# First expert weights of the last stage issued from SP's queue, behind its loads of slots, instead of from ACT's queue

## The chip, the cores and the metric

The kernel runs on 1 core of one Trainium2 chip. The metric is device time in microseconds of one execution, taken as the median of several executions; lower is better.

## What is computed

The reference is a stack of four blocks on x of 64 sequences by 128 tokens by 128 features. Each block adds a cross attention over a context of 120 tokens and a feed-forward part. Only the feed-forward part of the last block matters here: an attention over pairs of tokens across sequences, then a layer norm, a router and a mixture of 8 experts, of which each token takes the best two:

```python
probs = softmax(x @ router_weight); top_p, top_i = top_k(probs, 2)
# every (token, choice) goes to a slot of its expert, at most cap slots each
exp_in = padded_tokens.reshape(8, cap, 128)
act = gelu(einsum('ech,ehf->ecf', exp_in, moe_w1), approximate=False)
exp_out = einsum('ecf,efh->ech', act, moe_w2)
moe = zeros.at[padded_ids].add(exp_out * padded_probs)
return hidden_after_attn + moe
```

With 8192 tokens that is 16384 rows, each through a 128x512 first matrix, a GELU and a 512x128 second matrix of its own expert.

## The kernel before, in words

All engines run programs written out by hand, with waits on semaphores. The last stage is `moe()` on each compute engine, and the tail of the program of SP, which issues loads and stores only.

The 64 columns of tokens are handled in three parts of 16, 24 and 24 (`PART`). For each part DVE chooses the experts (`choose`), computes each row's slot (`place`) and writes the table of the expert of every 128-row block (`table`). POOL then deals the part's rows into the tensor `slots` in DRAM by indirect DMAs, two for each column (`deal`, line 2063). The slots are worked off in 38 groups of 512 rows (`NGR`); part 0 has groups 0 to 9, part 1 groups 10 to 23, part 2 groups 24 to 37 (`GROUP0` is 0, 10, 24).

For group g the steps are:

- SP loads the group's slots into one of four buffers (`slot_in`, line 551). It waits until PE and DVE are done with group g - 4, and at g = 0, 10 and 24 also until all rows of that part are dealt (`dealt0`, `dealt1`, `dealt2`).
- ACT loads the first matrices of the group's four blocks (`load_up`, lines 1258 and 1261: a register load, register arithmetic, four DMAs of 256 KB). The buffer `w1_sb` has room for two groups, so `load_up(g)` waits until PE's `up(g - 2)` is done. It is issued after ACT's GELUs of group g - 2.
- PE turns the slots (`turn`, line 967), DVE copies them (line 1903) and computes where each result goes (lines 1910 to 1917, `m_pick`), PE multiplies by the first matrices (`up`, line 976), ACT applies the GELU (line 1277), PE multiplies by the second matrices, which all stay on the chip (`down`, line 986), DVE weighs the result (line 1949, `m_y`), and POOL writes it back to the tensor `z` by four indirect DMAs (`hand_back`, line 2072).

PE works in the order `turn(g + 2)`, `up(g + 1)`, `down(g)`. DVE works in the order `turned(g + 2)`, other work, weighing of group g. There are five output buffers (`NOUT`), so the computing of places for a group waits until POOL's writes of five groups before have landed (`z_out`).

POOL's program is: 28 columns dealt, then `hand_back(g)` for each g. The other columns of part 1 are dealt after `hand_back(0)` to `hand_back(3)`, three a time (6 DMAs), those of part 2 after `hand_back(9)` to `hand_back(16)`, three a time.

Part 2 is normed, turned and routed between the groups: in the groups 2 to 7 PE also turns four of its columns (line 926) and computes their logits (line 933), DVE chooses in its turn 8, PE counts at group 9 (`scan`, lines 939 and 940), and DVE then places and writes the table (lines 1829 to 1878), ahead of its weighing of group 9.

SP's program has three more things between its loads of slots: after group 20 it loads the finished part 0 of `z` (2 MB), after group 31 it stores part 0 of the output, after group 34 it loads part 1 of `z` (3 MB).

Of the kernel before, what the change touches and what calls it, by code (L numbers as in the profile page):

```python
# [44 lines left out]
NE = 8  # L45
FF = 512
FC = FF // P
# [12 lines left out]
GROUP0 = tuple(sum(GROUPS[:c]) for c in range(3))  # L60
NGR = sum(GROUPS)
# [12 lines left out]
G0 = 2 * NE * FC  # L74


def build(nc, d, out):

    with ExitStack() as ctx:
        def sb(name, shape, dt=F32):  # L80
            return ctx.enter_context(nc.sbuf_tensor(name, shape, dt))
# [6 lines left out]
        w1_sb = sb("w1_sb", [P, NE, FF])  # L88
# [110 lines left out]
        expert_int = kv3[:, :, :].rearrange("p a n -> p (a n)")[:, 0:4 * NGR].bitcast(I32)  # L199
# [27 lines left out]
        S = {n: ctx.enter_context(nc.semaphore(n)) for n in names}  # L227
# [17 lines left out]
        def nth(name, s, i, k=1, n=1):  # L245

            return (USES[name].index(s) * NB + i) * n + k
# [37 lines left out]
        def at(tensor, i):  # L285

            if isinstance(i, int):
                return tensor[:, i, :]
            return tensor[:, bass.ds(i, 1), :].rearrange("p a n -> p (a n)")
# [26 lines left out]
        def part_of(g):  # L316
            return 0 if g < GROUP0[1] else 1 if g < GROUP0[2] else 2

        def fours(c):


            return range(PART0[c] // 4, (PART0[c] + PART[c]) // 4)
# [37 lines left out]
        def _(sp):  # L360
# [162 lines left out]
            by_group = slots.rearrange("(g j p) n -> g p j n", p=P, j=4)  # L523
            by_token = z.rearrange("(c p b) n -> c p b n", c=2, p=P)

            def load_z(first, last, sem):
                part = slice(first, last)
                sp.dma_start(h_all[:, part, :], by_token[0][:, part, :]).then_inc(S[sem], 16)  # L528
                sp.dma_start(xT_all[:, part, :], by_token[1][:, part, :]).then_inc(S[sem], 16)

            def handed_back(c):
                if c < 2:
                    sp.wait_ge(S["handed"], c + 1)
                else:
                    for b in range(NOUT):
                        sp.wait_ge(S[f"z_out{b}"], 64 * z_uses(b, NGR))
                sp.wait_ge(S["x_added"], PART0[c] + PART[c])

            def store_out(first, last):
                sp.wait_ge(S["x_final"], last // 4)  # L540
                part = slice(first, last)
                sp.dma_start(out[part].rearrange("b s n -> s b n"), x[:, part, :]).then_inc(S["out_done"], 16)

            for g in range(NGR):
                if g in GROUP0:
                    c = part_of(g)
                    sp.wait_ge(S[f"dealt{c}"], 2 * PART[c] * 16)
                if g >= NIN:
                    sp.wait_ge(S["m_T"], g - NIN + 1)
                    sp.wait_ge(S["m_pick"], 5 * (g - NIN + 1))  # L550
                sp.dma_start(slot_in[g % NIN], by_group[g]).then_inc(S[f"slot_in{g % NIN}"], 16)
                if g == GROUP0[1] + 10:
                    handed_back(0)
                    load_z(0, PART[0], "z_in0")
                if g == GROUP0[2] + 7:
                    store_out(0, PART[0])
                if g == GROUP0[2] + 10:
                    handed_back(1)
                    load_z(PART0[1], PART0[2], "z_in1")
            store_out(PART0[1], PART0[2])  # L560
            handed_back(2)
            for k in range(2):
                load_z(PART0[2] + 12 * k, PART0[2] + 12 * k + 12, f"z_in{2 + k}")
# [6 lines left out]
        def _(pe):  # L570
# [347 lines left out]
            def moe():  # L918
# [35 lines left out]
                def experts_of(g):  # L954


                    if g in GROUP0:
                        pe.wait_ge(S["tabled"], part_of(g) + 1)
                    _, offsets[g] = nc.values_load_multi_w_load_instructions(
                        offset_of[0:1, 4 * g:4 * g + 4], engines=[pe.engine], min_val=0, max_val=(NE - 1) * FF)  # L960
# [63 lines left out]
        def _(act):  # L1024
# [188 lines left out]
            def moe():  # L1213
                def factors(c):
                    part = slice(PART0[c], PART0[c] + PART[c])
                    act.wait_ge(S["sq_in"], 10 + c)
                    act.activation(t1[:, part], t1[:, part], ACT.Sqrt).then_inc(S["sq_out"], 1)

                def norm(c, t):
                    act.wait_ge(S["h_scaled"], c + 1)  # L1220
                    if t >= 2:
                        act.wait_ge(S["f_xn"], nth("f_xn", 13, 4 * t - 5))
                    for k in range(4):
                        i = 4 * t + k
                        act.activation(normed2[:, t % 2, k, :], at(h_all, i), ACT.Identity, bias=nmr[:, i:i + 1],  # L1225
                                       scale=rstd[:, i:i + 1]).then_inc(S["hn_ready"], 1)

                def copy(t, bank, dst, behind):


                    act.wait_ge(S["f_T"], nth("f_T", 13, 4 * t + 3))
                    if t >= behind:
                        act.wait_ge(S["f_lg"], 4 * (t - behind) + 4)
                    act.copy(dst, ps[:, bank, :]).then_inc(S["f_xT"], 4)

                def weigh(c):
                    part = slice(PART0[c], PART0[c] + PART[c])
                    act.wait_ge(S["route_act"], 2 * c + 1)
                    act.activation(t2[:, part], t2[:, part], ACT.Exp).then_inc(S["route_act"], 1)

                for c in range(2):
                    factors(c)
                    first, last = fours(c)[0], fours(c)[-1]
                    norm(c, first)
                    for t in fours(c):
                        if t < last:
                            norm(c, t + 1)
                        copy(t, t % 4, work[:, t % 4, :], 4)
                    weigh(c)

                def load_up(g):


                    if g in GROUP0:
                        act.wait_ge(S["tabled"], part_of(g) + 1)
                    if g >= 2:
                        act.wait_ge(S["f_up"], G0 + (g - 1) * FC)
                    _, experts = nc.values_load_multi_w_load_instructions(
                        expert_int[0:1, 4 * g:4 * g + 4], engines=[act.engine], min_val=0, max_val=NE - 1)
                    for r in range(4):  # L1260
                        act.dma_start(w1_sb[:, g % 2 * 4 + r, :],
                                      d["L3_W1"][bass.ds(experts[r], 1)].rearrange("a p f -> (a p) f")
                                      ).then_inc(S[f"up_in{g % 2}"], 16)

                late = fours(2)
                load_up(0)
                load_up(1)
                for g in range(NGR):
                    if g == 1:
                        factors(2)  # L1270
                    if 2 <= g < 8:
                        norm(2, late[g - 2])
                    if g >= 2:
                        act.wait_ge(S["f_down"], G0 // FC + g - 1)
                    for c in range(FC):
                        act.wait_ge(S["f_up"], G0 + g * FC + c + 1)
                        act.activation(hid[:, g % 2, c, :], ps[:, c, :], ACT.Gelu).then_inc(S["f_gelu"], 1)  # L1277
                    if g + 2 < NGR:
                        load_up(g + 2)
                    if 3 <= g < 9:  # L1280
                        copy(late[g - 3], 6, late_turned, 1)
                    if g == 10:
                        weigh(2)
# [24 lines left out]
            hidden_in()  # L1308
            attention(4)
            moe()  # L1310


# [869 lines left out]
```

## Time and profile before

| what | value |
|---|---|
| median of 3 runs | 2966.32 us (2960.86 to 2967.38) |
| the profiled execution | 2962.47 us, span 2960.6 us |
| PE busy | 2432.1 us, 82% |
| DVE busy | 2032.5 us, 69% |
| ACT busy | 1512.9 us, 51% |
| POOL busy | 729.7 us, 25% |

The span runs from the first to the last instruction; the profiled execution is one run of its own. The shares are means over many stages. The stage of the change is the last one, from about 2565 us to the end, some 13% of the span.

### The profile page before, as it was taken

How to read it: one execution, taken by the hardware profiler on the slowest of the kernel's cores; microseconds unless marked ns; L12 is line 12 of the kernel's file. 1: busy time of each engine (PE TensorE's matmuls, PEld its weight loads, DVE VectorE, ACT ScalarE, POOL GpSimd, SP SyncE). 2: the span in 40 equal slices, each digit the busy share in tenths (PEclk: the TensorE clock that was granted, in tenths of full speed). 3: DMA queues.
4: the chain of work that ended last, by engine and by line, in shares of the span. 5: the costliest groups of instructions: out<-in, count | busy, mean ns of one | idle time of the engine just before them, and what ended most of it. 6: DMA issues, size and time to landing. Idle time of an engine off the chain costs nothing. (4 is left out here: it accounts for less than half of the span.)

```text
span 2960.6 us, 124965 instructions
## 1 busy us (share of the span) xinstructions
PE 2432.1 (82%) x47651; PEld 1876.4 (63%) x47651; DVE 2032.5 (69%) x5655; ACT 1512.9 (51%) x3472; POOL 729.7 (25%) x991
## 2 busy tenths in 40 slices
PE   1999986599997999799989769996299994488795
PEld 1788865477773444577764357774277773488795
DVE  5777769688885777688872468887688885724233
ACT  3566655366663333566654246666555653332221
POOL 1344310244440000000000233331000000676753
PEclk9999996699998999899999879998599996699997
DMA  8334423222240000000000011111211112356574
GB/s 236 89 93 96 95 60 135 48 62 59 61 129 29 0 0 0 18 12 12 12 7 1 0 30 25 25 25 40 71 25 26 25 24 67 117 186 201 157 242 139
DMA packets 285430, 198.44 MB, mean 67 GB/s; under 512 B 138037, under 2 KB 246363, under 8 KB 284887
## 3 DMA queue, kind: packets, MB, share of 16 engines
q1 hardware_dynamic: 254422, 142.55, 18.7%
q10 hardware_dynamic: 21888, 39.86, 4.2%
q0 software_dynamic: 8960, 13.87, 1.4%
q8 instruction: 105, 1.72, 0.2%
q14 instruction: 55, 0.44, 0.0%
HBM read 145.16 MB, written 55.75 MB: 68 GB/s over the span
## 5 line engine op out<-in xcount | busy, mean ns | idle before, releaser
L1062 ACT ACTIVATE ex<-ps 120x1024 f32<-120x1024 f32 (+1 forms) x640 | 620.3, 1021 | 409.6 <-PE ps L650 409.6
L1460 DVE TENSOR_REDUCE negmax<-ps 128x8 f32<-128x960 f32 (+1 forms) x640 | 745.2, 1165 | 96.8 <-PE ps L609 86.8
L665 PE MATMUL ps<-ex,vpad 120*32 120x128 f32 (+1 forms) x10240 | 348.0, 276 | 40.0 <-issue 15.2
L644 PE MATMUL ps<-qk 32*120 32x128 f32 (+1 forms) x10240 | 364.8, 278 | 2.7 <-issue 2.7
L2016 POOL TENSOR_SCALAR h_all<-h_all 128x480 bf16<-128x480 int32 (+1 forms) x128 | 232.4, 1815 | 495.3 <-PE ps L650 375.5
L665 PEld LDWEIGHTS ps<-ex,vpad 120*32 120x32 f32 (+1 forms) x10240 | 269.2, 110 | 121.1 <-issue 120.9
L644 PEld LDWEIGHTS ps<-qk 32*120 32x120 f32 (+1 forms) x10240 | 318.1, 184 | 3.5 <-issue 3.3
L2063 POOL DMA_INDIRECT slots<-xw,slot_of x128 | 130.6, 1020 | 532.3 <-DVEq L1867 493.9
L1444 DVE SCALAR_TENSOR_TENSOR qk<-ps,cols,cpack 128x480 f32<-128x480 f32 (+1 forms) x320 | 228.6, 714 | 43.4 <-ACT qk L1045 43.4
L2024 POOL TENSOR_TENSOR x<-x,rows 128x128 f32 (+1 forms) x192 | 86.8, 454 | 603.7 <-DMA rows<-in_rows 318.0
L1277 ACT ACTIVATE ex<-ps 128x512 f32<-128x512 f32 x152 | 89.7, 597 | 219.7 <-PE ps L976 219.7
L1499 DVE RECIPROCAL rec<-ps 128x16 f32<-128x16 f32 x256 | 65.8, 257 | 195.0 <-PE ps L699 155.7
L683 PE MATMUL ps<-cpack,xn 128*128 128x128 f32 x320 | 91.3, 285 | 129.4 <-DMA xn<-u_dram 68.8
L1050 ACT COPY mT<-ps 128x128 bf16<-128x128 bf16 x320 | 84.9, 265 | 206.2 <-PE ps L617 206.1
L820 PE MATMUL ps<-h_all,xqT 128*128 128x512 f32 x384 | 184.1, 616 | 0.0
L986 PE MATMUL ps<-w_sb,ex 128*128 x1216 | 147.7, 282 | 23.6 <-DVE xqT L1949 10.1
L986 PEld LDWEIGHTS ps<-w_sb,ex 128*128 128x128 f32 x1216 | 143.8, 198 | 24.9 <-issue 24.9
L976 PE MATMUL ps<-qk,w_sb 128*128 128x128 f32 x1216 | 150.9, 286 | 9.7 <-issue 7.5
L976 PEld LDWEIGHTS ps<-qk,w_sb 128*128 128x128 f32 x1216 | 147.6, 202 | 10.5 <-issue 9.0
L674 PE MATMUL ps<-cpack,pv_sb 128*128 128x128 f32 x640 | 140.7, 302 | 4.8 <-ACT pv_sb L1058 4.8
L1370 DVE BATCH_NORM_STATS2 stats<-x (+1 forms) x512 | 131.9, 283 | 9.2 <-DMA x<-in_x 3.3
L650 PE MATMUL ps<-mT,selb 32*120 32x128 bf16 (+1 forms) x5120 | 134.0, 217 | 0.6 <-issue 0.5
(284 smaller groups left out, 4820.6 us busy)
## 6 DMA issues: line engine op xcount, KB each, us to landing
w_sb<-in_L_W ACTq DMA_DIRECT2D x152, 256.0 KB
h_all<-b_dram SPq DMA_DIRECT2D x256, 90.0 KB, 2.2
kv<-in_ctxT SPq DMA_DIRECT2D x256, 60.0 KB, 1.8
h_all<-in_mask SPq DMA_DIRECT2D x256, 60.0 KB, 1.9
slots<-xw SPq DMA_DIRECT2D x1, 10032.0 KB, 29.5
z<-xw SPq DMA_DIRECT2D x1, 8192.0 KB, 25.1
ffb<-slots SPq DMA_DIRECT2D x29, 264.0 KB, 3.4
b_dram<-h_all SPq DMA_DIRECT2D x64, 90.0 KB, 2.0
```

Source lines behind the costliest of these rows:

```text
L644: pe.matmul(bank(I, g)[:, k * P:(k + 1) * P], kblk[of, slot(I, 3), k * nk:(k + 1) * nk], qs[of, slot(I, 3), :], start=False, stop=False, s ...
L650: mm = pe.matmul(bank(I, g)[:, k * P:(k + 1) * P], selb[of, k, 0:nk], mT[of, slot(I, 3), :], start=False, stop=True, skip_group_check=True)
L665: mm = pe.matmul(pv_ps[of, b * P:(b + 1) * P], vpad[0:nk, j, 2 * k + b, of], ex[0:nk, j, h * P:(h + 1) * P], start=b == 0 and k == 0, stop ...
L674: mm = pe.transpose(tr_ps[:, b * P:(b + 1) * P], pv_sb[:, slot(I, 3), b * P:(b + 1) * P], ident)
L820: mm = pe.matmul(ps[:, j, :], xqT[:, j, tap:tap + P], wconv[:, tap, :], start=False, stop=tap == 2)
L976: mm = pe.matmul(ps[:, c, r * P:(r + 1) * P], w1_sb[:, g % 2 * 4 + r, c * P:(c + 1) * P], work[:, g % 4, r * P:(r + 1) * P], start=True, s ...
L986: mm = pe.matmul(ps[:, 4, r * P:(r + 1) * P], hid[:, g % 2, c, r * P:(r + 1) * P], w2_flat[:, bass.ds(offsets[g][r] + c * P, P)], start=c ...
L1062: act.activation(ex[0:nk, slot(I, 3), c * 1024:(c + 1) * 1024], pair_of(I, c)[0:nk].rearrange("p a n -> p (a n)"), ACT.Exp).then_inc(S["e_ ...
L1370: return dve.bn_stats(o, at(src, i))
L1444: dve.scalar_tensor_tensor(kblk[:, slot(I, 3), 0:HG * nk].rearrange("p (a n) -> p a n", a=HG), bc(front[:, 2 * P:2 * P + nk], HG), cols[:, ...
L1460: dve.tensor_reduce(negmax[:, slot(I, 3), 2 * HG * c:2 * HG * c + 2 * HG].rearrange("p (b a) -> p b a", b=2), pair_of(I, c)[:, :, 0:HG * n ...
L2016: pool.tensor_scalar(mask4[:, slot(I, 3), :, :].rearrange("p c n -> p (c n)"), raw[:, j, :, :].rearrange("p c n -> p (c n)"), 0.0, MASKED, ...
```

## The change

`load_up` moves from ACT's program to SP's. In the loop of SP over groups, `load_up(g - 3)` stands right behind the load of the slots of group g, for g of 3 and more; the last three follow after the loop. What `load_up` waits for (the table, and `up(g - 2)`), the buffers and the four DMAs stay as they are.

```diff
@@ SP's program
+            def load_up(g):
+                if g in GROUP0:
+                    sp.wait_ge(S["tabled"], part_of(g) + 1)
+                if g >= 2:
+                    sp.wait_ge(S["f_up"], G0 + (g - 1) * FC)
+                _, experts = nc.values_load_multi_w_load_instructions(
+                    expert_int[0:1, 4 * g:4 * g + 4], engines=[sp.engine], min_val=0, max_val=NE - 1)
+                for r in range(4):
+                    sp.dma_start(w1_sb[:, g % 2 * 4 + r, :],
+                                  d["L3_W1"][bass.ds(experts[r], 1)].rearrange("a p f -> (a p) f")
+                                  ).then_inc(S[f"up_in{g % 2}"], 16)
...
                 sp.dma_start(slot_in[g % NIN], by_group[g]).then_inc(S[f"slot_in{g % NIN}"], 16)
+                if g >= 3:
+                    load_up(g - 3)
                 if g == GROUP0[1] + 10:
...
+            for g in range(NGR - 3, NGR):
+                load_up(g)
             store_out(PART0[1], PART0[2])
@@ ACT's program
...
                 late = fours(2)
-                load_up(0)
-                load_up(1)
                 for g in range(NGR):
...
                         act.activation(hid[:, g % 2, c, :], ps[:, c, :], ACT.Gelu).then_inc(S["f_gelu"], 1)
-                    if g + 2 < NGR:
-                        load_up(g + 2)
```

On SP, around the load of the slots of group 10, the first of part 1, the program before reads as follows (`ffb` and `vpad` hold the four slot buffers; the third row stands for groups 4 to 6):

```order
L551 DMA ffb<-slots 128x4x132 x2
L551 DMA vpad<-slots 128x4x132
L551 DMA ffb<-slots 128x4x132 [waits m_pick,m_T] x3
L551 DMA vpad<-slots 128x4x132 [waits m_pick,m_T]
L551 DMA ffb<-slots 128x4x132 [waits m_pick,m_T] x2
L551 DMA ffb<-slots 128x4x132 [waits m_pick,m_T,dealt1]
L551 DMA vpad<-slots 128x4x132 [waits m_pick,m_T]
```

Loads of slots alone stand in a row there, and nothing else is queued behind the one that waits for `dealt1`.

The same place on SP now, from the load of slots of group 10 to that of group 11 (line 565 is the load of slots, 533 and 536 are `load_up(7)`):

```order
L565 DMA ffb<-slots 128x4x132 [waits m_pick,m_T,dealt1]
L533 TENSOR_LOAD kv3 [waits f_up]
L533 ISA x8
L536 ISA
L536 DMA w1_sb<-in_L3_W1 128x512
L536 ISA
L536 DMA w1_sb<-in_L3_W1 128x512
L536 ISA
L536 DMA w1_sb<-in_L3_W1 128x512
L536 ISA
L536 DMA w1_sb<-in_L3_W1 128x512
L565 DMA vpad<-slots 128x4x132 [waits m_pick,m_T]
```

The weights of group 7 are now issued behind the load of the slots of group 10, and so behind its wait for `dealt1`; in the same way those of group 21 stand behind the load of group 24 and its wait for `dealt2`.

On ACT, a piece of one group of the program before (line 1234 copies the turned columns of part 2, 1225 norms them, 1277 is the GELU):

```order
L1277 ACTIVATE ex<-ps 128x512 [waits f_up,f_down]
L1277 ACTIVATE ex<-ps 128x512 [waits f_up] x3
L1258 TENSOR_LOAD kv3 [waits f_up]
L1258 ISA x8
L1261 ISA
L1261 DMA w1_sb<-in_L3_W1 128x512
...
L1234 COPY ex<-ps 128x512 [waits f_lg,f_T]
```

And the same piece now:

```order
L1279 ACTIVATE ex<-ps 128x512 [waits f_up,f_down]
L1279 ACTIVATE ex<-ps 128x512 [waits f_up] x3
L1252 COPY ex<-ps 128x512 [waits f_lg,f_T]
L1243 ACTIVATE ex<-h_all,nmr,rstd 128x128 [waits f_xn,h_scaled]
L1243 ACTIVATE ex<-h_all,nmr,rstd 128x128 x3
```

The register load, the arithmetic and the four DMAs of each group are gone from between the GELUs and the copy.

## Rows read from the trace of the kernel before

**Rows 1.** Chain that ended last, 2570 to 2961 us: start, us, what

```profile
2653.28 5.31 DMA ffb<-slots
...
2686.88 0.68 DVE qk L1903
...
2789.74 0.97 POOL slots L2063
...
2918.13 3.59 PE ps L986 x32
```

**Rows 2.** Waits of SP's queue, 2570 to 2961 us: total, times, longest

```profile
SPq L551 <- DMA slots<-xw,slot_of: 53.7, 2, 33.7
```

**Rows 3.** Timeline of SP's queue: start, us, line, what

```profile
2567.48 0.36 SPq L551 DMA_DIRECT2D vpad<-slots  x1
...
2736.21 12.38 SPq L551 DMA_DIRECT2D ffb<-slots  x2
...
2791.93 6.44 SPq L551 DMA_DIRECT2D ffb<-slots  x3
...
2850.50 0.47 SPq L528 DMA_DIRECT2D h_all<-z  x1
```

**Rows 4.** Timeline of ACT, its queue's weight DMAs

```profile
2610.50 1.83 ACTq L1261 DMA_DIRECT2D w_sb<-in_L_W  x4
...
2853.46 1.98 ACTq L1261 DMA_DIRECT2D w_sb<-in_L_W  x4
```

**Rows 5.** Lines 1258 and 1261, 2628 to 2640 us: first to last start

```profile
L1258 ACTq TENSOR_LOAD <-kv x1: 446/446/446, 2631.1 to 2631.1; - x1
L1261 ACTq DMA_DIRECT2D w_sb<-in_L_W x4: 339/340/343, 2632.6 to 2634.1; - x4
```

**Rows 6.** DMA view of 2609 to 2619 us, 40 slices of 0.25 us

```profile
DMA  9400052000765999999999995180000700008000
```

**Rows 7.** Timeline of PE: start, us, line, what, idle before

```profile
2637.32 3.74 PE L976 MATMUL ps<-qk,w_sb 128*128 128x128 f32 x32
...
2647.18 3.74 PE L976 MATMUL ps<-qk,w_sb 128*128 128x128 f32 x32
...
2669.27 3.74 PE L976 MATMUL ps<-qk,w_sb 128*128 128x128 f32 x32
...
2760.72 3.83 PE L986 MATMUL ps<-w_sb,ex 128*128 x32 [2.63 <-DVE vpad L1949]
...
2779.24 3.74 PE L976 MATMUL ps<-qk,w_sb 128*128 128x128 f32 x32
...
2802.79 3.74 PE L976 MATMUL ps<-qk,w_sb 128*128 128x128 f32 x32
```

**Rows 8.** Timeline of DVE: placing of part 2, weighing of group 9

```profile
2673.21 0.36 DVE L1829 COPY pv_sb<-ps 128x192 f32<-128x192 f32 x1 [1.40 <-PE ps L940]
...
2686.27 0.68 DVE L1949 TENSOR_TENSOR xqT<-ps,pick_c 128x512 f32<-128x512 f32 x1
```

**Rows 9.** Timeline of POOL: first DMA of `hand_back(0)` and of `hand_back(9)`

```profile
2599.92 0.97 POOL L2072 DMA_INDIRECT z<-xn,z_row  x1 [0.30 <-issue]
...
2687.79 0.97 POOL L2072 DMA_INDIRECT z<-xqT,z_row  x1 [10.19 <-DVE pick_c L1911]
```

**Rows 10.** Timeline of PE around the load of part 1 of `z`

```profile
2855.87 3.74 PE L976 MATMUL ps<-qk,w_sb 128*128 128x128 f32 x32
...
2867.63 5.44 PE L976 MATMUL ps<-qk,w_sb 128*128 128x128 f32 x32 [4.00 <-issue]
...
2876.91 3.74 PE L976 MATMUL ps<-qk,w_sb 128*128 128x128 f32 x32
...
2884.49 3.74 PE L976 MATMUL ps<-qk,w_sb 128*128 128x128 f32 x32
```

**Rows 11.** DMA view of 2849 to 2873 us: issue, KB each, us to landing

```profile
xw<-z SPq DMA_DIRECT2D x1, 1536.0 KB, 14.2
```

**Rows 12.** Stretch view: us, granted clock, DMA share, GB/s of 2867 to 2873 us

```profile
2867.00:2873.00 6.00, 0.72 0.53 178
```

More of the change, by code:

```diff
@@ L1249, in moe @@
                     weigh(c)
[L1251 to L1263, printed above, removed]
                 late = fours(2)
-                load_up(0)
-                load_up(1)
                 for g in range(NGR):
```

## The prediction

> **What bounds the last stage now.** I read the chain that ended last first, then the timeline of each engine, then the waits of SP's queue. The chain [rows 1] goes through the stage in three stretches. First it is POOL, which deals part 1 into slots; at 2653.28 us, when the last row is dealt, SP issues the slots of group 10, and the reader is to see there that PE's work hangs on a load of SP's. Then PE and DVE route part 2; the chain leaves DVE at 2686.88 us. From there it is POOL again, with 4 writes and 6 deals for each group; its last deal is at 2789.74 us. Then it is PE up to its last product, begun at 2918.13 us, one group in 7.58 us (2884.49 less 2876.91 [rows 10]), followed by the last loads of `z` and the stores.
>
> The waits of SP's queue [rows 2] hold what matters most for this change. The loads of slots wait 53.7 us for the last deals, in two pieces, the longer one 33.7 us. The piece at group 10 ends at 2653.28 us [rows 1], so it began about 2619.6 us. The other, 20.0 us, ends at 2791.93 us [rows 3], where the slots of group 24 are issued. Today nobody needs SP in these pieces. ACT issues the weights past them.
>
> **What is removed and added.** ACT loses 38 register loads with their arithmetic and 152 DMAs. One set took from 2631.1 to about 2634.4 us (2634.1 + 0.34) [rows 5], so 3.3 us a group. ACT waits for PE in this stage and is nowhere long on the chain, so this gives back nothing; should a GELU come earlier, PE is not waiting for it. SP gains the same 3.3 us a group. In a group of 7.58 us it has room for that.
>
> What counts is the place. A set of weights now starts 1.5 us (2632.6 less 2631.1 [rows 5]) after SP has issued the load in front (0.36 us [rows 3]) and `up` of two groups before has ended. How long it then takes to land: the set issued at 2610.50 us [rows 4] keeps the DMA engines busy up to slice 27 of the view, 2615.75 us [rows 6], so 5.3 us from its first DMA. The slots of 264 KB stand in line before it; I add 0.6 us and take 5.9 us. Below I allow 5.3, above 7.9 (2.6 us for slots that go at a third of the weights' pace, as small rows may).
>
> **First stall, at group 7.** `load_up(7)` stands behind the slots of group 10. First DMA: 2653.28 + 0.36 + 1.5 = 2655.1 us; landed: + 5.9 = 2661.0 us. `up(7)` began at 2637.32 us [rows 7], so PE stands still for about 20 us and runs 23.7 us late. No deadlock: the deals wait for `hand_back(3)` at most, long done by then. Follow PE to the router. Groups 7 and 8 take 9.86 us each (2647.18 less 2637.32 [rows 7], with the norm's turning and the logits between), the first one more for a slow start. That price is in the rows: after an idle of 4.00 us the products of `up` took 5.44 us instead of 3.74, and the group 9.28 us instead of 7.58, 1.7 us more [rows 10]; the mean granted clock of that stretch was 0.72 [rows 12]. After 20 us I take 1.9. So `up(9)` begins at 2661.0 + 2 x 9.86 + 1.9 = 2682.6, `up(10)` 7.6 us later at 2690.2 us, against 2669.27 before [rows 7]. From there the path was: `up(10)` 3.6 us, the scan, DVE's placing from 2673.21 us, and the weighing of group 9 at 2686.27 us [rows 8], 17.0 us after the start of `up(10)`. DVE's choice of experts fits under `down(8)` and `up(10)`. The weighing of group 9 now comes at 2690.2 + 17.0 = 2707.2 us, **20.9 us** later. POOL had waited 10.19 us for it [rows 9], and from its next DMA at 2687.79 us it goes without a pause to its last deal. So the whole 20.9 us passes on to that deal, 2789.74 us before.
>
> **Between.** The first weights now come behind four loads of slots, the last one issued at 2567.48 us [rows 3]: landed at 2567.84 + 1.5 + 5.9 = 2575.2 us, which may hold `up(0)` some us. POOL does not take up `hand_back(0)` before 2599.92 us [rows 9], and PE waits at group 7 anyhow: nothing. In POOL's second stretch every load of slots waits for DVE, and the weights behind it. The tightest is group 19: slots of group 22 issued about 2748.2 us (end of the row at 2736.21 [rows 3]), weights landed 2748.6 + 1.5 + 5.9 = 2756.0 us, `up(19)` done by 2759.6 us; `down(18)` began at 2760.72 us after an idle of 2.63 [rows 7]. Covered by 1 us, and POOL sets the pace there. Times here are those of before, all shifted by 20.9 us.
>
> **Second stall, at group 21.** `load_up(21)` stands behind the slots of group 24, issued at 2791.93 us. Landed: + 0.36 + 1.5 + 5.9 = 2799.7 us, against `up(21)` at 2779.24 us before [rows 7]. Then `up(21)` 3.6 + 1.9 slow, `down(20)` 3.6, one turn 0.4: `up(22)` at 2809.2 us, `up(23)` at 2816.8 us instead of 2802.79 us [rows 7]. From there PE is the bound, so **14.0 us** more stay. The weights of a group in this stretch start 1.5 us after `up` of two groups before and land 7.4 us after it, and are wanted 11.6 us after it (two groups of 7.58 less the 3.6 of `up`): covered by 4.2 us.
>
> **Third, the load of part 1 of z.** Before, SP issued it at 2850.50 us [rows 3], ACT the weights of group 31 at 2853.46 [rows 4]. PE idled 4.00 us and began `up(31)` at 2867.63 us instead of 2863.45 (2855.87 + 7.58); with the slow start it lost 5.9 us [rows 10]. Now the weights of group 31 are ahead of `z` and those of group 32 behind it, wanted at 2871.0 us. `z` is issued about 2855.3 us. It took 14.2 us beside the weights [rows 11], and may take 9 alone; slots and weights then want 5 us: landed between 2869 and 2874.5 us. A stall of 0 to 3.5 us, and up to 1.7 us for the start. I take 3.9 in place of 5.9: **2.0 us back**, bounds 5.9 back and 0.7 lost (14.2 holding).
>
> One page speaks to this load. The Trainium skill (DMA: Bandwidth & Descriptors, Queues, rings and completion order) says that a DMA engine takes turns between the queues that have work. By that rule a queue of its own lets weights pass into a big load at once, and on one queue they stand behind all of it. The trace of before shows weights going on beside `z`, though slowly enough for PE to idle 4.00 us; the rule alone would make the third stall longer, the row of 14.2 us bounds it at the 0.7 us above.
>
> **Sum**, against the profiled execution of 2962.47 us (span 2960.6, so 1.9 us around it): 2962.5 + 20.9 + 14.0 - 2.0 = 2995.4 us. That execution is 3.9 us under the median of the runs, 2966.32; from that the sum is 2999.2. I predict 2997 us.
>
> **Rivals.**
> - Part of the first stall is absorbed. POOL idled 10.19 us before `hand_back(9)` [rows 9] and DVE waited too. If slack on the way takes 10 of the 20.9 us, the time is 2987. Against it: the idle ends at the very weighing that comes late, and I found no gap in PE, scan and placing. Chance 0.07.
> - SP's line is too short also in PE's last stretch. It decides where a set lands more than 4.2 us later than I think. If each of 14 groups then loses 1 us, the time is 3011. For it: slots and weights in one line, 14.2 us for the big load. Against: the engines have time between the sets. Chance 0.06.
> - Not slower: the queue does not matter. Weights would start as early as they do today, and the loss of 5.9 us at `z` would go: 2966.3 - 5.9 = 2960 us. It needs the weights of group 7 issued by 2637.3 - 5.9 = 2631.4 us; SP's wait would have to end some 22 us sooner than the 2653.28 in the rows. Chance 0.03. A page has a rule that comes to this: the Trainium skill (DMA: Bandwidth & Descriptors, Issuing engines are not separate DMA queues) says that DMAs of all engines run on the same 16 DMA engines and that issuing from several "will only save the time on the sequencer". By that rule alone only ACT's 3.3 us a group would move to SP, and the time would stay. The traces so far show a second thing that the issuing engine decides: what its DMAs wait behind.
> - That the change does not do what it says I leave out: the order of SP's rows shows it.
>
> **Numbers.** The forecast (both stalls, in full) has 0.84. Its ends: both landings at 5.3 us, slow starts of 1.7, 5.9 back at `z`: 2997 - 1.2 - 0.4 - 3.9 = 2991; landings at 7.9 us, 0.7 lost at `z`: 2997 + 4.0 + 0.4 + 2.7 = 3004; and 2 us each way for the run taken as the base. The range reaches to the two neighbours: 2986 to 3010. Slower by over 0.2% (6 us, about what a measurement of this kernel can tell) 0.96, faster by that 0.02, within it 0.02.
>
> **What will show it.** PE idle about 20 us before `up(7)` near 2661 us and about 17 us before `up(21)` near 2821 us, with first products of over 5 us; the weighing of group 9 near 2707 us; `up(31)` without a stall, `up(32)` with a small one; no weight DMAs on ACT's queue. The prediction is wrong if the weights of group 7 land much before 2660 us, or if the weighing of group 9 is late by clearly less than 20 us.

## The result, and the profile after

| | before | after |
|---|---|---|
| median of the runs, us | 2964.89 (4 runs, 2960.86 to 2967.38) | 2991.72 (4 runs, 2991.17 to 2993.94) |
| profiled execution, us | 2962.47, span 2960.6 | 2993.94, span 2992.0 |

The ratio is 1.010 with a 95% interval of 1.0088 to 1.0113, so the changed kernel is 26 to 34 us slower. By medians alone it is 26.8 us; the two profiled executions are 31.5 us apart. The prediction was 2997 us, in a range of 2986 to 3010.

The page of the kernel after shows the move of the queue: the weights' bytes are now in SP's queue q1, and the queue of ACT is gone from the table. In the group of `up`, the idle time of PE just before it (last numbers) is 57.2 us; before the change the same group had 9.7. (`issue` stands where the profile shows nothing that released the engine.)

```profile
q1 hardware_dynamic: 276310, 182.40, 22.6%
L994 PE MATMUL ps<-qk,w_sb 128*128 128x128 f32 x1216 | 150.6, 285 | 57.2 <-issue 57.2
```

The waits of SP's queue in the last stage (total, times, longest, in us) have the wait for the deals of [rows 2] nearly as it was. It did not grow; what stands behind it did.

```profile
SPq L565 <- DMA slots<-xw,slot_of: 51.9, 2, 31.9
```

The timeline of SP's queue (start, duration, line, what) around its two long waits and the load of `z`. To be seen: no weights between 2607.51 us and the slots of group 10 at 2651.20, and again none between 2779.57 and the slots of group 24 at 2810.74. Before, slots of groups 10 and 24 were issued at 2653.28 [rows 1] and 2791.93 us [rows 3].

```profile
2607.51 1.88 SPq L536 DMA_DIRECT2D w_sb<-in_L_W  x4
2651.20 0.38 SPq L565 DMA_DIRECT2D ffb<-slots  x1
2653.24 1.88 SPq L536 DMA_DIRECT2D w_sb<-in_L_W  x4
...
2779.57 1.88 SPq L536 DMA_DIRECT2D w_sb<-in_L_W  x4
2810.74 0.38 SPq L565 DMA_DIRECT2D ffb<-slots  x1
2812.85 1.91 SPq L536 DMA_DIRECT2D w_sb<-in_L_W  x4
...
2886.44 1.88 SPq L536 DMA_DIRECT2D w_sb<-in_L_W  x4
...
2888.84 0.64 SPq L543 DMA_DIRECT2D xw<-z  x1
2890.50 8.32 SPq L565 DMA_DIRECT2D vpad<-slots  x1
2900.39 2.55 SPq L536 DMA_DIRECT2D w_sb<-in_L_W  x4
```

The timeline of PE, products of `up` alone, with PE's idle time before a row in brackets. They answer to [rows 7, 10]: groups 5 and 6, then 7 to 10, then 21 and 23, then 31 to 33.

```profile
2609.80 3.74 PE L994 MATMUL ps<-qk,w_sb 128*128 128x128 f32 x32
2618.67 3.74 PE L994 MATMUL ps<-qk,w_sb 128*128 128x128 f32 x32
2659.30 6.75 PE L994 MATMUL ps<-qk,w_sb 128*128 128x128 f32 x32 [31.61 <-issue]
2671.18 3.74 PE L994 MATMUL ps<-qk,w_sb 128*128 128x128 f32 x32
2680.05 3.74 PE L994 MATMUL ps<-qk,w_sb 128*128 128x128 f32 x32
2687.63 3.74 PE L994 MATMUL ps<-qk,w_sb 128*128 128x128 f32 x32
...
2818.56 5.68 PE L994 MATMUL ps<-qk,w_sb 128*128 128x128 f32 x32 [18.88 <-issue]
2835.66 3.74 PE L994 MATMUL ps<-qk,w_sb 128*128 128x128 f32 x32
...
2896.33 3.74 PE L994 MATMUL ps<-qk,w_sb 128*128 128x128 f32 x32
2906.59 5.44 PE L994 MATMUL ps<-qk,w_sb 128*128 128x128 f32 x32 [2.52 <-issue]
2915.88 3.74 PE L994 MATMUL ps<-qk,w_sb 128*128 128x128 f32 x32
```

And the timelines of DVE and POOL at the weighing of group 9 and the first write that waited for it, the rows that answer to [rows 8, 9].

```profile
2691.57 0.36 DVE L1829 COPY pv_sb<-ps 128x192 f32<-128x192 f32 x1 [2.20 <-PE ps L958]
2704.82 0.68 DVE L1949 TENSOR_TENSOR xqT<-ps,pick_c 128x512 f32<-128x512 f32 x1
2706.34 0.97 POOL L2072 DMA_INDIRECT z<-xqT,z_row  x1 [12.46 <-DVE pick_c L1911]
```

The span grew by 31.4 us, and these rows hold all of it. The first row gives points in time, the others distances between two. That the slots of group 10 came 2.08 us sooner is no gain of the stage: POOL's first deal of part 1 had begun at 2565.68 us against 2568.05.

| stretch | before, us | after, us | difference |
|---|---|---|---|
| slots of group 10 issued, at | 2653.28 | 2651.20 | -2.1 |
| from there to POOL's `hand_back(9)` | 34.51 | 55.14 | +20.6 |
| from there to the slots of group 24 (POOL sets the pace) | 104.14 | 104.40 | +0.3 |
| from there to `up(23)` | 10.86 | 24.92 | +14.1 |
| `up(23)` to `up(33)`, with the load of `z` | 81.70 | 80.22 | -1.5 |
| `up(33)` to the end | 76.1 | 76.1 | 0 |

### The profile page after: what moved, and what is told of

It reads as the page before. It is cut to its first block, busy times and chain, and to the rows that moved or that the text cites. A ratio compares the mean times of both kernels' runs of the same rounds, so it can differ in the third digit from the quotient of the medians.

```text
span 2992.0 us, 124963 instructions
## 1 busy us (share of the span) xinstructions
PE 2426.5 (81%) x47651; PEld 1871.3 (63%) x47651; DVE 2033.6 (68%) x5655; ACT 1516.6 (51%) x3472; POOL 730.6 (24%) x991
## 4 chain that ended last, share of the span: by engine, by line
PE 68%; DVE 9%; issue 8%; ACT 5%; POOL 4%; SPq 2%; DMA 2%; ACTq 1%; POOLq 0%; DVEq 0%
PE ps L662 10%; PE ps L683 10%; PE ps L838 6%; PE ps L655 5%; PE ps L623 4%; PE ps L692 3%; PE ps L627 3%; PE ps L994 3%; ACT ex L1080 3%; POOL slots L2063 3%; PE ps L1004 3%; PE ps L668 2%; PE ps L708 2%; PE ps L709 2%; DVE negmax L1460 2%
## 5 line engine op out<-in xcount | busy, mean ns | idle before, releaser
L994 PE MATMUL ps<-qk,w_sb 128*128 128x128 f32 x1216 | 150.6, 285 | 57.2 <-issue 57.2
```

Source lines behind the costliest of these rows:

```text
L994: mm = pe.matmul(ps[:, c, r * P:(r + 1) * P], w1_sb[:, g % 2 * 4 + r, c * P:(c + 1) * P], work[:, g % 4, r * P:(r + 1) * P], start=True, s ...
```

## The experiments

Theory: an engine's queue takes its DMAs in the order of the program, so SP's two waits for the last deals hold back every set of weights behind them, and this alone costs the time. Rivals: SP's queue, or one queue for slots and weights, is itself slower; and the time goes somewhere between the stalls. Each ratio below is to runs of the kernel before on the same chip. Their median is 2963.99 us for the kernels with one set ahead (everywhere, or at one place) and with the copy first; 2962.33 us for those with three sets ahead and one group behind; 2961.27 us for the held ACT queue and the pieces of `z`.

### One set of weights ahead of the slots, everywhere

```diff
             for g in range(NGR):
+                if g >= 3:
+                    load_up(g - 3)
                 if g in GROUP0:
...
-                if g >= 3:
-                    load_up(g - 3)
```

> All loads of weights stay on SP's queue, but load_up(g - 3) stands ahead of the load of the slots of group g and of its waits. Theory (the waits for the deals of parts 1 and 2 hold back the weights of groups 7 and 21): both stalls go, up(7) and up(21) begin as before, and only the 1.5 us that the changed kernel gained at the load of z remain: 2963 us, 29 us under the changed kernel. Rival (one queue for slots and weights, or SP's issue time, costs the time): little changes, 2985 to 2992 us.

Measured: 2977.69 us, ratio 1.0044 (1.0031 to 1.0058), where 2963 was expected. The edit gave back 14 us, about half. PE's timeline shows why:

```profile
2627.74 3.74 PE L994 MATMUL ps<-qk,w_sb 128*128 128x128 f32 x32
...
2658.72 5.91 PE L994 MATMUL ps<-qk,w_sb 128*128 128x128 f32 x32 [20.30 <-issue]
...
2809.70 5.53 PE L994 MATMUL ps<-qk,w_sb 128*128 128x128 f32 x32 [7.55 <-issue]
```

`up(7)`, the first row, no longer waits. `up(8)` and `up(22)`, the next two, now do. With one set taken out, the sets of groups 8 and 22 are the first behind the waits, and land where those of 7 and 21 did. The expectation had overlooked them: the wait at group 10 has `load_up` of 7, 8 and 9 behind it that PE wants before it can route part 2.

### The same at one place alone

The edit for group 7; the other kernel has `GROUP0[2]` in both places, for group 21.

```diff
+                if g == GROUP0[1]:
+                    load_up(g - 3)
...
-                if g >= 3:
+                if g >= 3 and g != GROUP0[1]:
                     load_up(g - 3)
```

> As the changed kernel, but the weights of group 7 alone are issued ahead of the slots of group 10 and their wait. Theory: the first stall goes (20.6 us in the trace of the changed kernel), the second of 14.1 us stays: before + 14.1 - 1.5, so 2977 to 2978 us. Rival (time lost anywhere else in the line of SP): about 2992 us. Rival (the two are not additive, since a late part 2 hides some of the second): less than 14 us or more than 21 us come back.

> As the changed kernel, but the weights of group 21 alone are issued ahead of the slots of group 24 and their wait. Theory: the second stall goes, the first stays in full: before + 20.6 - 1.5, so 2984 us. Rival (not additive): 2992 or 2970 us.

Measured: with group 7's set ahead 2985.86 us, 1.0074 (1.0058 to 1.0089); with group 21's ahead 2985.82 us, 1.0076 (1.0061 to 1.0092). Both stalls moved by a group, `up(8)` in the first kernel and `up(22)` in the second:

```profile
2661.09 6.64 PE L996 MATMUL ps<-qk,w_sb 128*128 128x128 f32 x32 [21.74 <-issue]
```

```profile
2818.35 5.16 PE L996 MATMUL ps<-qk,w_sb 128*128 128x128 f32 x32 [6.20 <-issue]
```

A set taken ahead is thus worth about one group of PE, not the whole wait. Both expectations said that a stall goes, and both stalls stayed. The second kernel came near its 2984 us by luck, not for the reason given.

### All three sets ahead of each wait

```diff
+            early = [p + k for p in GROUP0[1:] for k in (-3, -2, -1)]
             for g in range(NGR):
+                if g in GROUP0[1:]:
+                    for k in (3, 2, 1):
+                        load_up(g - k)
...
-                if g >= 3:
+                if g >= 3 and g - 3 not in early:
                     load_up(g - 3)
```

> The changed kernel, but ahead of each of the two waits for deals SP issues the weights of all three groups that would stand behind it (7, 8, 9 and 21, 22, 23). Everything else, the load of z too, stays as in the changed kernel. Theory: both stalls go, 1.5 us stay gained at z: 2962 us, within 3 us of before. Rival (queue or issue time): 2970 us or more.

Measured: 2963.58 us, ratio 1.0003 (0.9994 to 1.0011). The whole loss is gone, and every set of weights is still on SP's queue. SP's timeline shows weights of four groups issued ahead of the slots of group 10, the last three as PE freed their buffers:

```profile
2612.92 26.95 SPq L536 DMA_DIRECT2D w_sb<-in_L_W  x16
2654.82 0.38 SPq L569 DMA_DIRECT2D ffb<-slots  x1
```

So SP as the issuing engine, and one queue for slots and weights, cost at most 3.3 us by this interval. The gain at `z` that the changed kernel also has could hide another one to three us.

### Three sets ahead of one wait, the other left as it is

The same edit with `GROUP0[1:2]`, then with `GROUP0[2:3]`.

> As the run before it, but the three loads ahead for part 1 alone. Theory: the second stall stays alone: 2964 + 14.1 - 1.5 = 2977 us. Rival (the two stalls hide each other in part): above 2980 us.

> The three loads ahead for part 2 alone. Theory: the first stall stays alone: 2964 + 20.6 - 1.5 = 2983 us, and this and the run before add up to the 33 us of the changed kernel over a base of 2962. Rival (they hide each other in part): above 2986 us.

Measured: only the second stall left, 2974.61 us, 1.0042 (1.0026 to 1.0059), 12.3 us over before. Only the first left, 2983.10 us, 1.0076 (1.0060 to 1.0092), 20.8 us over. Together 33.1 us. Each of the two kernels has the gain at `z` for itself, so the table of the traces gives 20.6 + 14.1 - 2 x 1.5 = 31.7 us for their sum. The intervals are wide (7.7 to 17.5 us and 17.8 to 27.3 us): the stalls add up as far as these runs can tell, and a few us that one hides of the other would not show. PE before `up(21)` of the first of these kernels, and before `up(7)` of the second:

```profile
2801.66 5.89 PE L998 MATMUL ps<-qk,w_sb 128*128 128x128 f32 x32 [20.27 <-issue]
```

```profile
2659.83 6.27 PE L998 MATMUL ps<-qk,w_sb 128*128 128x128 f32 x32 [31.15 <-issue]
```

### The wait alone, put on ACT's queue

The kernel before, with ACT made to wait for the same deals before it issues the weights of groups 7 and 8, and 21 and 22. SP's queue has no weights.

```diff
+                    held = [p - 3 for p in GROUP0[1:]]
-                    if g + 2 < NGR:
+                    if g + 2 < NGR and g + 2 not in held and g + 1 not in held:
                         load_up(g + 2)
...
+                    if g + 1 in held:
+                        c = part_of(g + 4)
+                        act.wait_ge(S[f"dealt{c}"], 2 * PART[c] * 16)
+                        load_up(g + 1)
+                        load_up(g + 2)
```

> The kernel before, weights on ACT's queue throughout, but ACT waits for the deals of part 1 before it issues the weights of group 7 and for those of part 2 before group 21, behind its GELUs of groups 6 and 20 and behind its copy. Theory (the time hangs on the wait alone, not on the queue): both stalls appear, up(7) near 6 us after the last deal of part 1 has landed, and the time is 2963 + 20.6 + 14.1, some 2996 us, with nothing gained at the load of z. Rival (the stalls need the shared queue): well under 2990 us.

Measured: 2999.80 us, ratio 1.0123 (1.0107 to 1.0138), 38.5 us over before. ACT's weights and SP's slots now start together; the two rows of ACT's queue are the weights of two groups each, the row of SP the slots of group 10:

```profile
2656.18 5.41 ACTq L1261 DMA_DIRECT2D w_sb<-in_L_W  x8
...
2819.09 5.13 ACTq L1261 DMA_DIRECT2D w_sb<-in_L_W  x8
```

```profile
2654.79 0.36 SPq L551 DMA_DIRECT2D ffb<-slots  x1
```

```profile
2665.10 5.48 PE L976 MATMUL ps<-qk,w_sb 128*128 128x128 f32 x32 [30.38 <-issue]
...
2825.45 5.52 PE L976 MATMUL ps<-qk,w_sb 128*128 128x128 f32 x32 [19.01 <-issue]
```

The wait without the change of queue costs as much as the change, and some more: `up(7)` starts 10.3 us after the slots of group 10 instead of 8.1, and nothing comes back at `z`, where PE idles 3.79 us before `up(31)`. ACT itself stands still in this wait too, but the work that PE next needs of it, the GELU of group 7, can't begin before `up(7)`. With the three-ahead kernel this settles the cause from both sides.

### ACT's copy ahead of its weights

This asks why PE took 8.87 us a group after the change (2618.67 less 2609.80) where the prediction had 9.86. In the kernel before, `load_up` stands between the GELUs and the copy of the turned columns on ACT; here the copy goes first.

```diff
+                    if 3 <= g < 9:
+                        copy(late[g - 3], 6, late_turned, 1)
                     if g + 2 < NGR:
                         load_up(g + 2)
-                    if 3 <= g < 9:
-                        copy(late[g - 3], 6, late_turned, 1)
```

> The kernel before, weights on ACT's queue, but in each group ACT copies the turned columns of part 2 ahead of load_up instead of behind it. In the changed kernel PE's groups 3 to 8 took 8.87 us where they took 9.86 before. Theory: that us a group came from the copy that waited behind ACT's register loads and DMAs, so PE's groups take 8.87 us here too, up(9) still waits for the slots of group 10, and the time is that of before, within 3 us. Rival (the us a group comes from the queue): 9.86 us a group here. Rival (it reaches the end): 2955 to 2960 us.

Measured: 2960.67 us, ratio 0.9995 (0.9985 to 1.0005): the same time. ACT's timeline of the kernel before has the copy behind the weights, with an idle of 2.75 us in which ACT loads registers and issues the DMAs; with the copy first that idle ahead of it is gone.

```profile
2610.50 1.83 ACTq L1261 DMA_DIRECT2D w_sb<-in_L_W  x4
2612.45 0.58 ACT L1234 COPY ex<-ps 128x512 f32<-128x512 f32 x1 [2.75 <-issue]
```

```profile
2613.14 0.58 ACT L1234 COPY ex<-ps 128x512 f32<-128x512 f32 x1
2614.97 1.83 ACTq L1261 DMA_DIRECT2D w_sb<-in_L_W  x4
```

PE's groups are 8.87 us apart here too, now with the weights on ACT's queue:

```profile
2608.87 3.74 PE L976 MATMUL ps<-qk,w_sb 128*128 128x128 f32 x32
...
2617.74 3.74 PE L976 MATMUL ps<-qk,w_sb 128*128 128x128 f32 x32
```

So the 1.0 us a group came from what ACT issued ahead of its copy. It buys no time by itself: PE takes `up(9)` only behind the turning of the slots of group 10, whose load waits for the last deal of part 1, so PE just waits longer there.

### Weights one group behind the slots instead of three

The new `load_up(g - 1)` stands ahead of the wait and the slots of group g.

```diff
+            load_up(0)
+            load_up(1)
             for g in range(NGR):
+                if g >= 3:
+                    load_up(g - 1)
...
-                if g >= 3:
-                    load_up(g - 3)
...
-            for g in range(NGR - 3, NGR):
-                load_up(g)
+            load_up(NGR - 1)
```

> All weights on SP's queue; load_up(0) and load_up(1) ahead of the first slots, then load_up(g - 1) ahead of the load of the slots of group g, so that groups 7, 8, 9 and 21, 22, 23 all have their weights issued before SP waits for the deals. Theory (the place behind the two waits is the whole cause, and three groups stand behind each, of which moving one alone gave back half): no stall at the deals. The load of part 1 of z now also comes later, behind load_up(33), so the loss of 5.9 us there should nearly vanish: 2958 us. Rival (SP's issuing or one shared queue costs several us in itself): 2970 us or more, as in the run with one load ahead.

Measured: 2961.64 us, ratio 0.9998 (0.9989 to 1.0008). No stall at the deals, as expected; the gain expected at `z` (2958 us) did not come. PE's `up(33)` and `up(34)`, and SP's rows:

```profile
2877.76 3.74 PE L995 MATMUL ps<-qk,w_sb 128*128 128x128 f32 x32
...
2890.99 5.98 PE L995 MATMUL ps<-qk,w_sb 128*128 128x128 f32 x32
```

```profile
2871.62 0.64 SPq L543 DMA_DIRECT2D xw<-z  x1
2875.45 8.19 SPq L536 DMA_DIRECT2D w_sb<-in_L_W  x4
```

Group 33 to group 34 takes 13.23 us instead of 7.58: whichever weights are next behind `z` come late. Here they were used 15.5 us after their issue began, on a queue shared with `z`; before, on a queue of their own, 14.2 us (2867.63 less 2853.46 [rows 10, 4]). With the slow start behind it, `up(35)` began at 2900.81 us, so two groups lost 7.9 us (2900.81 less 2877.76, less 15.16) against 5.9 before. So the shared queue cost some 2 us more at this place, in one trace of each, and most of the loss was there with a queue of their own too.

### The load of z in six pieces

Part 1 of `z` is loaded in pieces of 4 columns behind the slots of groups 32 to 37; DVE waits for all of them. Once on the three-ahead kernel (weights on SP's queue), once on the kernel before (weights on ACT's).

```diff
-                if g == GROUP0[2] + 10:
-                    handed_back(1)
-                    load_z(PART0[1], PART0[2], "z_in1")
+                if g >= NGR - 6:
+                    k = g - (NGR - 6)
+                    if k == 0:
+                        handed_back(1)
+                    load_z(PART0[1] + 4 * k, PART0[1] + 4 * k + 4, "z_in1")
...
-                dve.wait_ge(S["z_in1"], 32)
+                dve.wait_ge(S["z_in1"], 6 * 32)
```

> The three loads of weights ahead of each wait for deals, and the load of part 1 of z in six pieces of four columns, one behind the slots of each of the groups 32 to 37, in place of one of 3 MB behind group 34. Theory (weights wait in line behind the whole load of z): the stall of 2.4 to 2.9 us and the slow start behind it go, so 2 to 4 us less than without pieces, 2959 us. Rival (the time at z is that of the bytes, whatever the order): 2962 to 2963 us.

> The kernel before, weights on ACT's queue, with the load of part 1 of z in the same six pieces. Theory: the idle of 4.0 us and the slow start of 1.7 before up(31) go, 5 to 6 us less than before, 2957 us, 0.9981 of it. Rival (bytes): as before.

Measured: 2959.34 us, 0.9989 (0.9979 to 0.9998), and 2956.48 us, 0.9979 (0.9970 to 0.9989). PE in the second of them has no idle there, and its groups stand 7.58 us apart:

```profile
2864.11 3.74 PE L978 MATMUL ps<-qk,w_sb 128*128 128x128 f32 x32
...
2871.69 3.74 PE L978 MATMUL ps<-qk,w_sb 128*128 128x128 f32 x32
```

This is the best version run: 4.8 us under the kernel before, and some 35 us under the changed one by the two ratios (0.998 against 1.010). The third stall is thus shown too, and that it hangs on the load of `z` in one piece. Between ACT's queue and SP's the intervals overlap, so a preference of 2.9 us is not established.

## Why the prediction was right, and where its steps were off

- **The place in the queue decides: right.** The forecast put both losses at the sets behind the slots of groups 10 and 24, and the trace has them there. The three-ahead kernel takes the order away and keeps the queue: 1.0003. The held ACT queue keeps the order and leaves the queue: 1.0123.
- **Landing 7.7 us after the issue of the slots: right.** `up(7)` began 8.1 us after it, `up(21)` 7.8 us.
- **First stall, 20.9 us: measured 20.6, by errors that cancel.** The landing was 0.4 us later than taken, the way from `up(10)` to the weighing 0.2 us longer. The slow start was taken as 1.9 us and was 3.0: 6.75 us instead of 3.74 for the first products. The groups behind it were taken as 9.86 us. After the slow start, group 8 took 8.87 us, and the same 1.0 us was off group 7 (11.88 less 3.0). The failed step is the sentence that ACT's relief "gives back nothing": the copy of the turned columns had stood behind the register loads and DMAs of `load_up` on ACT, as the copy-first kernel shows. It gave 2 us back between `up(7)` and `up(9)`. That the sum still came out within 0.3 us is luck.
- **PE idle of about 20 us before `up(7)`: 31.6.** The prediction's own times, 2661.0 less 2637.32, already made it 23.7. The rest is that PE stood at group 7 about 9.8 us sooner (8.87 behind `up(6)` at 2618.67, so near 2627.5). Of this 2.0 us was there at `up(0)`, 2570.06 against 2572.01 us. Most of the rest, 6.5 us, goes with the same missed relief: from `up(3)` on the groups stood 8.87 us apart, where before they had stood 9.9 to 11.6; in the copy-first kernel they stood 8.87 to 8.94 us apart up to `up(7)`. This part of the idle costs nothing, since the end of the wait is set by the deals.
- **No absorption on the way: right.** From `up(10)` to the weighing took 17.2 us against 17.0, and from `hand_back(9)` to the slots of group 24 it took 104.4 us against 104.1. The kernels with one stall left, at 12.3 and 20.8 us, bear it out within their wide intervals.
- **Second stall, 14.0 us: measured 14.1.** Here the steps came out one by one: landing 7.8 us after the slots, 9.5 us from `up(21)` to `up(22)`, 7.6 to `up(23)`.
- **Load of `z`, 2.0 us back: 1.5.** `up(31)` ran without a stall and `up(32)` idled 2.52 us, both as forecast. Group 31 took 10.26 us and group 32 9.29 instead of 7.58, together 4.4 us lost where 3.9 was taken.
- **The rival that SP's line is too short in PE's last stretch** fell: from `up(23)` to `up(33)` there is no idle but the one at `z`. **The rival that the queue does not matter** also fell for this change, but only because of the waits. The rule of the Trainium skill (DMA: Bandwidth & Descriptors, Issuing engines are not separate DMA queues), that issuing from several engines will only save the time on the sequencer, agrees with the three-ahead kernel at 1.0003. By that rule alone the changed kernel would have kept its time too; it measured 1.010.
- **The base.** The terms against the profiled execution gave 2995.4 us; that execution measured 2993.94. The slots of group 10 came 2.1 us sooner, and the terms together were 0.6 us low (32.9 taken, 33.5 in the table). The forecast of 2997 lies 5.3 us above the median of 2991.72: 1.6 us was added for the choice of the base, 1.5 is the difference just named, and the profiled execution is itself 2.2 us above that median.

## What to carry to other kernels

Before moving a DMA to another engine's queue, list the waits that this engine goes through between the old place and the new, and for each count all sets behind it until the next wait, not only the first. If the consumer needs them before the wait ends, issue every one of them ahead of it; taking only the first one ahead moves the stall by one turn of the consumer. A large load whose data nobody needs at once can go in pieces between the small ones; here that was worth 4.8 us with the weights on ACT's queue.

## What was not expected of the hardware

- After an idle of 31.61 us PE's first 32 products took 6.75 us instead of 3.74, and after 2.52 us 5.44. The stretch view (us, busy times, granted clock, DMA share, GB/s) has the granted clock at 0.54 in the first, close to the lower level of 1.2 GHz, then 1.00, the full 2.4 GHz, and 0.72 in the last. After 18.88 us the products took 5.68. So the price of a stop does not simply grow with its length: 3.0, 1.9 and 1.7 us for 31.6, 18.9 and 2.5 us. Nor does the length alone decide whether there is a price. At the same place before `up(32)` the three-ahead kernel idled 2.40 us, its products took 3.81 us, and the granted clock stayed at 1.00 (2877 to 2882 us); the kernel with the first stall alone idled 2.27 us, its products took 5.34 us, and the clock was 0.72 (2893 to 2899 us). These are single executions, and what decides between the two is open.

```profile
2659.00:2666.00 7.00, 6.70 (x34) 6.73 (x35) 0.00 (x0) 1.79 (x3) 0.97 (x1) 0.54 0.66 223
2666.00:2672.00 6.00, 6.00 (x57) 6.00 (x56) 1.31 (x3) 1.08 (x2) 0.38 (x1) 1.00 0.48 167
2906.00:2912.00 6.00, 5.41 (x34) 5.44 (x35) 0.00 (x0) 1.79 (x3) 3.09 (x4) 0.72 0.82 258
```

- Behind the load of `z` the issue of one load of slots took SP 8.32 us instead of 0.38, and in the one-behind kernel a set of weights 8.19 us instead of 1.88. On ACT's queue, beside the same load on SP's, the weights took 1.98 us to issue [rows 4]. So in these traces a large DMA ahead on the same queue held the issuing engine as well, not only the data. Which limit of the queue this is was not tried.
